# A decoder layer on eight cores: P V two tiles behind its softmax, with a third buffer for the transposed P

**Profile.** The page is one execution under the profiler, slowest core; times in us unless marked ns, Lnnn a source line. Parts: engine busy times, 40 slices in busy tenths (PEclk is TensorE's granted clock), DMA queues, the critical chain, the costliest instruction groups (busy, mean ns, idle before and its releaser), DMA issues.

```text
span 2252.1 us, 31522 instructions; the slowest of 8 cores (2242.5 to 2252.1 us)
## 1 busy us (share of the span) xinstructions
PE 2161.1 (96%) x12016; PEld 1125.0 (50%) x12016; DVE 840.8 (37%) x1755; ACT 647.1 (29%) x732; POOL 85.1 (4%) x93
## 2 busy tenths in 40 slices
PE   5899999999999699999999999999999999999996
PEld 3566566656765444444444444444444444444442
DVE  1354455455555645214114113113123123123556
ACT  0233333333333411520420420420510411411424
POOL 0000000000001132000000000000000000000000
PEclk9899999999999799999999999999999999999998
DMA  9655546546557633310110210200200200200313
GB/s 246 156 92 98 121 74 109 86 83 99 89 95 113 138 113 131 131 57 1 59 54 1 73 40 1 85 29 1 85 29 1 84 29 6 80 29 19 132 38 150
DMA packets 175506, 171.77 MB, mean 76 GB/s; under 512 B 136960, under 2 KB 136960, under 8 KB 170112
## 3 DMA queue, kind: packets, MB, share of 16 engines
q1 hardware_dynamic: 161648, 110.51, 19.3%
q0 software_dynamic: 13712, 59.25, 12.3%
HBM read 153.48 MB, written 16.78 MB: 76 GB/s over the span
## 4 chain that ended last, share of the span: by engine, by line
PE 92%; DMA 3%; SPq 2%; DVE 1%; issue 1%; ACT 0%; POOL 0%; DVEq 0%; ACTq 0%; POOLq 0%
PE ps L988 39%; PE ps L1047 17%; PE ps L787 9%; PE ps L761 8%; PE ps L976 5%; PE ps L775 4%; PE ps L804 3%; PE ps L1033 2%; PE ps L824 2%; DMA AWa<-AWa 2%; SPq L245 1%; PE ps L857 1%; DMA AWa<-xkv 1%; PE ps L895 1%; DMA wst<-wqk 0%
## 5 line engine op out<-in xcount | busy, mean ns | idle before, releaser
L988 PE MATMUL ps<-AZa,wst 128*128 128x512 bf16 x4096 | 885.5, 379 | 3.0 <-DVE AZa L619 3.0
L988 PEld LDWEIGHTS ps<-AZa,wst 128*128 128x128 bf16 x4096 | 400.6, 98 | 486.2 <-issue 3.3
L1047 PE MATMUL ps<-AZa,AWa 128*128 128x512 bf16 x1792 | 388.1, 379 | 0.0
L667 DVE SCALAR_TENSOR_TENSOR AWa<-ps,usc_s,gsb 128x512 bf16<-128x512 f32 x128 | 90.2, 746 | 699.8 <-PE ps L988 699.8
L494 ACT ACTIVATE gsb<-ps,gsc_s 128x512 f32<-128x512 f32 x128 | 80.9, 683 | 933.4 <-PE ps L988 933.4
L1047 PEld LDWEIGHTS ps<-AZa,AWa 128*128 128x128 bf16 x1792 | 175.3, 98 | 211.5
L787 PE MATMUL ps<-wst,AXa 128*128 128x256 bf16 x1792 | 204.8, 273 | 0.0
L692 DVE TENSOR_TENSOR AXa<-ps,AXa 128x512 f32<-128x512 f32 x192 | 130.5, 690 | 189.5 <-PE ps L1047 167.2
L787 PEld LDWEIGHTS ps<-wst,AXa 128*128 128x128 bf16 x1792 | 175.3, 98 | 26.4
L540 DVE TENSOR_SCALAR_CACHE_REDUCE AWa<-ps 128x512 f32<-128x512 f32 x192 | 124.7, 687 | 113.7 <-PE ps L804 113.7
L396 ACT ACTIVATE AWa<-AWa,negm 128x256 f32<-128x256 f32 (+7 forms) x128 | 159.5, 1246 | 17.6 <-DVE negm L552 17.6
(11 more groups left out here) (84 smaller groups left out, 1145.7 us busy)
## 6 DMA issues: line engine op xcount, KB each, us to landing
stg<-wgu SPq DMA_DIRECT2D x64, 512.0 KB, 3.5
stg<-wd SPq DMA_DIRECT2D x64, 256.0 KB, 2.7
wst<-wqk POOLq DMA_DIRECT2D x24, 512.0 KB, 6.2
AWa<-xkv SPq DMA_DIRECT2D x8, 1024.0 KB, 17.7
wst<-wv POOLq DMA_DIRECT2D x8, 1024.0 KB, 10.3
AZa<-xkv SPq DMA_DIRECT2D x8, 1024.0 KB, 17.9
AXa<-wout POOLq DMA_DIRECT2D x16, 512.0 KB, 17.0
AWa<-xq SPq DMA_DIRECT2D x8, 1024.0 KB, 5.1
```

Of the source, the lines that this page charges most:

```text
L988: r = e.matmul(ps[bank + th][:], wbf[w][:, dc * 128:(dc + 1) * 128], XNT[:, dc * 1024 + th * 512: dc * 1024 + th * 512 + 512], start=(dc = ...
L1047: r = e.matmul(ps[bank][:], HB[:, kk * 1024 + t * 128: kk * 1024 + t * 128 + 128], WD[:, kk * 2048 + b * 512: kk * 2048 + b * 512 + 512], ...
```

**Old kernel.**

| | before |
|---|---|
| three timed runs | 2249.62, 2509.75 and 2644.53 us |
| the profiled execution | 2253.67 us |
| its span, slowest core (core 7) | 2252.1 us |
| spans of all cores | 2242.5 to 2252.1 us |
| mean granted TensorE clock, by core | 0.984 to 0.989 |
| TensorE busy (matmul) | 2161.1 us (96%) |
| VectorE busy | 840.8 us (37%) |
| ScalarE busy | 647.1 us (29%) |

**Reference program.**

```python
qkv = einsum('bsd,ed->bse', x, w_qkv) + b_qkv            # 3 x 2048 columns
scores = einsum('bhqd,bhkd->bhqk', q, k) / sqrt(128)     # causal mask added
attn = softmax(scores + causal, axis=-1)
out = einsum('bhqk,bhkd->bhqd', attn, v)
x = layernorm(x + out.reshape(B, S, D) @ w_out.T + b_out)
# (wq - 128) * scale[:, None] for gate, up and down, I = 8192
h = silu(x @ Wg.T) * (x @ Wu.T)
y = layernorm(x + h @ Wd.T)
```

**Change tried.** P V of tile n-2 is issued where that of tile n-1 was, so the last two tiles' P V stand at the end of attention. Pt2 gets a third buffer, which is the byte buffer stg4[1]; the transpose of tile n now waits for P V of tile n-3 and has three semaphores in turn. Pb2 keeps two buffers, so the normalising of tile n still waits for the transpose of tile n-2. The eviction of O moves one tile later. As stg4[1] is in use through attention, its weight load goes behind the last P V, and the casts of the second chunk go behind the first tile of the output projection.

```diff
--- before.py
+++ after.py
@@ -139,7 +139,7 @@
         c_dma = ent(nc.semaphore("c_dma"))
         b_dma = ent(nc.semaphore("b_dma"))
         x_dma = [ent(nc.semaphore(f"x_dma{i}")) for i in range(8)]
-        pt_dma = [ent(nc.semaphore(f"pt_dma{i}")) for i in range(2)]
+        pt_dma = [ent(nc.semaphore(f"pt_dma{i}")) for i in range(3)]
         wk_dma = [ent(nc.semaphore(f"wk_dma{i}")) for i in range(2)]
         wq_dma = ent(nc.semaphore("wq_dma"))
         wv_dma = ent(nc.semaphore("wv_dma"))
@@ -223,7 +223,7 @@
         YB = [reg(AZa, 8192 * i, 2048, F32) for i in range(4)]
         S32 = [reg(AWa, 8192 * i, 2048, F32) for i in range(2)]
         Pb2 = [reg(AWa, 16384 + 4096 * i, 2048, BF16) for i in range(2)]
-        Pt2 = [reg(AWa, 24576 + 4096 * i, 2048, BF16) for i in range(2)]
+        Pt2 = [reg(AWa, 24576 + 4096 * i, 2048, BF16) for i in range(2)] + [stg4[1][:].bitcast(BF16)]
         xt = [reg(AWa, 8192 * i, 2048, F32) for i in range(3)]
         xnb = [reg(AWa, 24576 + 4096 * i, 2048, BF16) for i in range(2)]
         HB = reg(AWa, 16384, 8192, BF16)
@@ -269,25 +269,27 @@
                 if n == 4 * NQT:
                     e.dma_start(wide[:], bass.AP(bout_d, 0, [[0, 128], [1, D]])).then_inc(wide_dma, 16)
                     load_gu(0)
-                    load_gu(1)
                 nkt = 2 * (n % NQT + 1)
                 e.wait_ge(pn_ok, n + 1)
-                if n >= 2:
-                    e.wait_ge(av_mm, n - 1)
-                e.dma_start(Pt2[n % 2][:, 0:nkt * 128].rearrange("p (m q) -> p m q", m=nkt),
-                            Pb2[n % 2][:, 0:nkt * 128], transpose=True).then_inc(pt_dma[n % 2], 16)
+                if n >= 3:
+                    e.wait_ge(av_mm, n - 2)
+                e.dma_start(Pt2[n % 3][:, 0:nkt * 128].rearrange("p (m q) -> p m q", m=nkt),
+                            Pb2[n % 2][:, 0:nkt * 128], transpose=True).then_inc(pt_dma[n % 3], 16)
             for t in range(NQT):
                 if t < 2:
                     e.wait_ge(pn_ok, NH * NQT)
                 elif t == 2:
                     e.wait_ge(pa_tr, NH * NQT - DMA_T)
                     e.wait_ge(pb_tr, (NH * NQT - DMA_T) // 2)
-                    for i in range(2):
-                        e.wait_ge(pt_dma[i], 16 * (DMA_T // 2))
+                    for i in range(3):
+                        e.wait_ge(pt_dma[i], 16 * len(range(i, DMA_T, 3)))
                 else:
                     e.wait_ge(xs_dma[t % 3], 16 * (t // 3))
                     e.wait_ge(xb_ok, t - 2)
                 e.dma_start(xt[t % 3], xq_d.ap()[t]).then_inc(xq_dma[t % 3], 16)
+                if t == 2:
+                    e.wait_ge(av_mm, NH * NQT)
+                    load_gu(1)
             load_wd(0)
             load_wd(1)
             for ic in range(NIC):
@@ -413,7 +415,7 @@
                     if n >= DMA_T and j >= 4:
                         m = n - DMA_T
                         e.wait_ge(pb_tr, 4 * (m // 8) + j - 3)
-                        e.activation(Pt2[n % 2][:, 1024:256 * (j + 1)], PTb[:, 0:256 * (j - 3)],
+                        e.activation(Pt2[n % 3][:, 1024:256 * (j + 1)], PTb[:, 0:256 * (j - 3)],
                                      AF.Identity).then_inc(ptb_cp, 1)
                     if h <= END:
                         if j == 0:
@@ -476,8 +478,9 @@
 
             e.wait_ge(c_dma, 16 * 4)
             gate_cast(0)
-            gate_cast(1)
             for t in range(NQT):
+                if t == 1:
+                    gate_cast(1)
                 e.wait_ge(mv_ok, t + 1)
                 e.activation(std[:], mv[:, 1:2], AF.Sqrt, bias=c_eps[:]).then_inc(std_ok, 1)
                 e.wait_ge(xn_ok, t + 1)
@@ -562,7 +565,7 @@
                 s = n % 2
                 e.wait_ge(rv_ok, n + 1)
                 if 2 <= n < DMA_T + 2:
-                    e.wait_ge(pt_dma[s], 16 * (n // 2))
+                    e.wait_ge(pt_dma[(n - 2) % 3], 16 * ((n - 2) // 3 + 1))
                 e.tensor_scalar_mul(Pb2[s][:, 0:L], S32[s][:, 0:L], rvec[:, s:s + 1]).then_inc(pn_ok, 1)
 
             def evict_o(g):
@@ -600,7 +603,7 @@
                     if n >= DMA_T:
                         w = min(1024, 256 * (j + 1))
                         e.wait_ge(pa_tr, n - DMA_T + 1)
-                        e.tensor_copy(Pt2[n % 2][:, 0:w], PTa[:, 0:w]).then_inc(pta_cp, 1)
+                        e.tensor_copy(Pt2[n % 3][:, 0:w], PTa[:, 0:w]).then_inc(pta_cp, 1)
                     if n + 2 < NH * NQT:
                         scores(n + 2)
                     if n + 1 < NH * NQT:
@@ -609,7 +612,7 @@
                         row_max(n + 2)
                     if n + 1 < NH * NQT:
                         normalise(n + 1)
-                    if j % 4 == 0 and n:
+                    if j % 4 == 1 and n > 1:
                         evict_o(n // 4 - 1)
             evict_o(2 * NH - 1)
 
@@ -630,8 +633,9 @@
                                     -128.0).then_inc(u_cast, 1)
 
             up_cast(0)
-            up_cast(1)
             for t in range(NQT):
+                if t == 1:
+                    up_cast(1)
                 x = xt[t % 3]
                 e.wait_ge(bias_ok, t + 1)
                 for half in range(2):
@@ -814,7 +818,7 @@
                 if j % 4 == 0 and n:
                     e.wait_ge(o_cp, n // 4)
                 if n < DMA_T:
-                    e.wait_ge(pt_dma[n % 2], 16 * (n // 2 + 1))
+                    e.wait_ge(pt_dma[n % 3], 16 * (n // 3 + 1))
                 else:
                     e.wait_ge(pta_cp, n - DMA_T + 1)
                     if j >= 4:
@@ -823,7 +827,7 @@
                 for m in range(nkt):
                     a = e.matmul(ps[5][:, (j % 4) * 128:(j % 4) * 128 + 128],
                                  V2[(h // 2) % 2][:, m * 256 + (h % 2) * 128: m * 256 + (h % 2) * 128 + 128],
-                                 Pt2[n % 2][:, m * 128:(m + 1) * 128],
+                                 Pt2[n % 3][:, m * 128:(m + 1) * 128],
                                  start=(m == 0), stop=(m == nkt - 1))
                     if m == nkt - 1:
                         a.then_inc(av_mm, 1)
@@ -945,8 +949,9 @@
                                 proj_v(group_no(h, "v", 1), vg, v0 + 1)
                             else:
                                 proj_k(END_K0, h + 2, 0)
-                    if n:
-                        values(n - 1)
+                    if n >= 2:
+                        values(n - 2)
+            values(NH * NQT - 2)
             values(NH * NQT - 1)
 
             e.wait_ge(o_cp, 2 * NH)
```

**Predicted.** TensorE was taken to bound the kernel, busy 2161.1 of 2252.1 us. Stalls 11.4 - 1, plus clock 2.7, minus about 1 at the end: 12 us less, from 2250 to 2253 to 2239 us, range 2231 to 2251.

**Effect.** Change in run time: -0.5%.

The changed kernel takes 0.995 of the time before, with a 95% interval of 0.9931 to 0.997, so about 11 us less, and between 7 and 16. It took 2239.22 to 2245.15 us; the kernel before took 2249.22 to 2257.11 us in the same comparison, and the middle values of the two (2242.4 and 2250.4 us) are 8 us apart. Runs of either kernel in which the cores of one die ran longer at a lower granted clock (up to 2654 us) are left out of all times and ratios from here on.

A forecast was written before the change was run, and what follows sets the result against it.

The forecast's parts named there:

- the places of the stalls: P V's five waits for the transpose of P, 11.4 us in all, longest 5.0, were put at the starts of heads.
- Each transpose gets one more tile of TensorE's work before P V needs it: At P V: over 4 us more TensorE work covers four of five stalls whole and most of the 5.0 us one.
- I leave 1 us of stall: At P V's waits for transposes: of 11.4 us before, 1 us was expected to remain after the change.
- VectorE's waits for late transposes stay as before: At VectorE's normalising, still with two buffers: 20.5 us in six waits stay, off TensorE's path while below a tile.
- The prediction's rival: Waits move to VectorE's normalising and return through the scores; end and casts cost 4 us more: 2256 us; no separate chance.
- The clock: Projection groups behind the two long stalls took 5.01 and 4.91 us, usually 3.6; 2.7 us was expected back.
- The end of attention and the late casts: One more P V behind the last softmax costs about 1 us; late load and casts fall into output projection slack.

**Why the prediction was right, and where its steps were off.**

The forecast was 2239 us, 12 us less, in a range of 2231 to 2251 us; the change brought about 11 us (ratio 0.995, 0.9931 to 0.997, which is 7 to 16 us), and its runs took 2239.22 to 2245.15 us.

The main cause is that P V waited for DMA transposes which a load of V weights (1 MB, issued by GpSimd at the end of every second head) makes late, and that one more tile of TensorE's work now lies between a transpose and the P V that reads it. On every core of the kernel before, the transpose issued 0.2 to 0.3 us behind such a load landed 0.1 to 1.8 us after the load did, which is 8.1 to 15.0 us after its own issue; the median of all transposes is 4.0 us. P V's waits for transposes went from 11.4 us in five to 1.3 us in one on the slowest cores, plus a new wait of 4.1 us. Two runs show that this is all the change gains: with a sixteenth of that load, the kernel before took 2235.43 to 2236.70 us and the changed one 2235.31 to 2238.91 us, the same, and neither waited longer than 2.0 us for a transpose on any core. The prediction named the places of the stalls, the starts of heads, and not this cause.

- Each transpose gets one more tile of TensorE's work before P V needs it. This held, at the four smaller stalls fully. The transpose of tile 16 (the first of head 2) was issued at 177.4 us in the changed kernel, again behind the load of V weights (177.26 us), and again took long, 11.0 us against 10.9 before; P V simply wasn't there yet. What the prediction passed over is that this lives on the third buffer. P V two tiles behind with only two buffers made the kernel slower, ratio 1.0335, with 231.6 us of waits on VectorE, because a transpose has to wait for the later P V to empty its buffer. And the third buffer with the old lag gave a ratio of 0.9978 by another road: the transpose starts up to 2.5 us before the load instead of after it. A third buffer can be spent on an earlier start or on a later use. Here the later use brought more: TensorE reached head 14 at 691.2 us on average against 698.3 (701.8 before), because around tile 32 it waited 0 to 4.4 us, by core, against 3.9 to 9.5.

- "I leave 1 us of stall." This term was mis-sized: on the slowest core 5.4 us were left (4.1 + 1.3), on the others 0 to 4.7. The 4.1 us, and all but 1.4 us at most of what any other core has, is around tile 32 (the first of head 4, at about 265 us), where the prediction took 5.0 us of stall as a wait that one more tile nearly covers. It missed what made this stall twice as long as the next: the bias row of 1 MB and gate and up weights (two loads of 512 KB before, one now) stand ahead of this transpose in its own queue, and 1 MB of V weights comes at the same moment. The transpose took 13.3 us there before and 15.7 us after the change. With those two loads put eight tiles later, three buffers and P V one tile behind, the transpose landed in 3.3 us, and the kernel took 2236.08 to 2239.95 us (ratio 0.9928, 0.9906 to 0.9951), at least as fast as the changed one.

- VectorE's waits for late transposes stay as before, 20.5 us, off TensorE's path while below a tile. This failed: they doubled to 41.3 us on the slowest core (28.3 to 45.8 by core, against 18.2 to 20.6), with a longest of 9.4 us, over two tiles. The late transposes explain only a part: with a sixteenth of the V load the changed kernel's VectorE still waited 0.3 to 27.8 us by core for transposes and that of the kernel before 0.7 to 3.8, at no cost to TensorE that can be seen. At tile 32 they came back to TensorE through the eviction of O, which stands behind the normalising on VectorE and holds the PSUM bank that the next P V writes: 4.1 us. This is most of the 5.4 us above. The prediction's rival, that the waits would move to VectorE and return to TensorE, was thus partly true, by the eviction and, for 0.5 us in two waits, by the scores.

- The clock. The prediction gave back 2.7 us for two projection groups that were slow behind a stall. Right behind both stalls the granted clock of the kernel before was 0.50 of full speed (the lower level, 1.2 GHz). The first group is back to speed: the granted clock between 175 and 200 us was 0.93 on average before and 1.00 after. The second isn't: between 265 and 300 us it was 0.90 before and 0.95 after, and the group behind the stall took 4.75 us against 4.91. By those rows 1.4 us + 0.2 us came back and not 2.7.

- The end of attention and the late casts. The last two heads were expected about 1 us longer; the mean over the cores is 0.3 us (76.9 to 77.2), within their spread of 75 to 79 us. The late load and casts were expected to cost nothing, and from the output projection to the end the cores took 1468.3 to 1468.9 us, against 1467.9 to 1469.2 before.

The sum came out close in part by luck. On the slowest cores its terms measured 6.0 us of stall instead of 10.4, 1.6 us of clock instead of 2.7, and 0.3 us lost at the end instead of 1: 7.3 us and not 12. The slowest cores of the two profiled runs are 8.5 us apart, the means over the cores 10.3 us, and the ratio gives 11 us, with 7 at the lower end of its interval. On the mean of the cores 7.5 us are waits of P V; what the rest is made of wasn't taken apart.

**What to carry to other kernels.**

Before you give a wait more slack, look at what makes the thing waited for late: here moving two loads away from a third, together with the third buffer, gave as much as the longer lag (ratio 0.9928 against 0.995; the loads moved without the third buffer weren't tried). A longer distance between producer and consumer needs a buffer more, or it takes the slack away at the other end (1.0335 here). And a consumer that reads later doesn't free the engine that must wait for the same transfer for another reason; follow what stands behind it in its order.

**What was not expected of the hardware.**

A transpose by DMA usually lands 4 us after its issue here (median 4.0 before). Issued 0.2 to 0.3 us behind a 1 MB load of V weights in GpSimd's queue, it landed 0.1 to 1.8 us after that load, in all six places and on all eight cores of the kernel before: at tile 16 after 10.9 us, as the load did. Issued 2.4 us ahead of the load it took 4.2 us. Behind two loads of 1.5 MB in its own queue it was held even when it was issued 0.9 us ahead of the load of V weights: 17.9 us, the load landing at the same time; with those two loads elsewhere it took 3.3 us, with the 1 MB 2.5 us after its issue. So 2 to 3 us in the order of issue decide over 5 to 7 us of landing. An earlier issue is no sure cover, though: with the loads apart, two transposes issued 1.1 and 1.4 us ahead of a load of V weights took 11.0 and 8.5 us, each on one core.

Between 181 and 187 us of the kernel before, while the load and the transposes were both under way, the queues moved (packets, MB, share of the 16 engines; q0 is GpSimd's queue, q1 that of the transposes):

```profile
q0 software_dynamic: 129, 1.02, 93.0%
q1 hardware_dynamic: 78, 0.02, 2.2%
```

In the 3.3 us behind that 754 packets of the transposes' queue followed. The Trainium skill, page "DMA: Bandwidth & Descriptors", section "Queues, rings and completion order", says that each DMA engine takes turns between the queues that have work, a packet at a time. The rows agree with that in so far as some packets of the transposes passed while those of the load did. As the transposes' packets are small (under 512 B, against about 8 KB for the load's), this gave them 2% of the bytes, and in time they came out as if they had waited for the whole load. That the turns are the reason fits the rows but isn't shown; the views don't show single turns.

The share of time in which the DMA engines were busy between 115 and 710 us was 0.54 to 0.57, by core, before and 0.63 to 0.67 with the change, at nearly the same rate (93 to 96 GB/s before, 95 to 98 after). With three buffers and P V one tile behind it was 0.56 to 0.60. What the added busy time is wasn't looked into.

On the slowest core of the changed kernel one transpose was late away from any load of V weights. It was issued at 295.3 us, 0.2 us before a load of 512 KB of Q weights, and landed after 17.3 us, 1.9 us after that load; the 1.3 us of P V's wait for a transpose are behind it. So here too a load and a transpose issued together landed together. The load took 15.2 us, where the median of its kind is 7.8; why stays open.
